# Gram products of a recommendation tower: one sample and a quarter of TensorE's columns per matmul, in place of two samples and half of the columns

## The diff under test

One constant. A Gram matmul took 2 samples (58 weight columns, 52 streamed columns) and wrote 58 PSUM partitions from partition 0 or 64; two of them covered a group of 4 samples. It now takes 1 sample (26 weight columns, 26 streamed columns) and writes 26 partitions from partition 0, 32, 64 or 96; four of them cover the group.

```diff
-HALVES = 2
+HALVES = 4
 JH = J // HALVES                                       # J = 4: was 2, is 1
 GRAM_COLS = JH * NEIGHBOURS                            # was 52, is 26
 GRAM_ROWS = (JH - 1) * SLOT_PITCH + NEIGHBOURS         # was 58, is 26
 HALF_ROWS = JH * SLOT_PITCH                            # was 64, is 32
```

## The computation

```python
e = jnp.stack([tbl_0[ids[:, 0]], ..., tbl_25[ids[:, 25]]], axis=1)      # 2048 x 26 x 128
combined = jnp.concatenate([r_dense_output[:, None, :], e], axis=1)     # 27 vectors
interactions = jnp.einsum('bfd,bgd->bfg', combined, combined)
iu, ju = jnp.triu_indices(27, k=1)
z = jnp.concatenate([r_dense_output, interactions[:, iu, ju]], axis=1)
h = jnp.concatenate([z, r_dense_output], axis=1)                        # 607 columns
h = jnp.maximum(h @ W_top1 + b_top1, 0.0)                               # 607 x 512
h = jnp.maximum(h @ W_top2 + b_top2, 0.0)                               # 512 x 256
y = h @ W_top3                                                          # 256 x 1
```

## Baseline

| | |
|---|---|
| median of 3 runs | 367.44 us (367.35 to 367.66) |
| the profiled execution | 368.09 us, of which the span of the profile is 366.3 us |
| mean granted TensorE clock | 0.995 |
| TensorE matmul (PE) busy | 338.0 us (92%); between 63 and 343 us of the span 39.37 to 39.98 us of every 40 |
| TensorE weight load (PEld) busy | 315.0 us (86%) |
| VectorE (DVE) busy | 240.6 us (66%) |
| ScalarE (ACT) busy | 183.8 us (50%) |
| GpSimd (POOL) busy | 260.1 us (71%) |
| the chain that ended last | POOL 50%, "issue" 17%, PE 16%, DMA 8%, DVE 6% |

### One profiled run, no edit

How to read it: one execution, slowest core, us unless ns; L and a number is a source line. 1 busy time by engine, 2 the same in 40 slices (tenths; PEclk the granted TensorE clock), 3 DMA queues, 4 the chain that set the end, 5 groups by cost and what they waited for, 6 DMA issues and landing times.

```text
span 366.3 us, 9964 instructions
## 1 busy us (share of the span) xinstructions
PE 338.0 (92%) x4022; PEld 315.0 (86%) x4022; DVE 240.6 (66%) x240; ACT 183.8 (50%) x382; POOL 260.1 (71%) x280
## 2 busy tenths in 40 slices
PE   0567879999999999999999999999999999999897
PEld 0566768998899988998899988998899988998786
DVE  7689768957679284947679284947679284953130
ACT  1766874344634545344644545344644544444453
POOL 5777777777777777777777777777777777777320
PEclk9989999999999999999999999999999999999999
DMA  7999693243132522343132512343132522312210
GB/s 157 245 246 249 193 336 92 70 112 127 53 94 60 180 50 62 89 128 108 51 92 58 180 50 63 89 119 117 51 92 57 180 50 57 93 50 58 52 25 0
DMA packets 19256, 38.76 MB, mean 106 GB/s; under 512 B 6767, under 2 KB 9281, under 8 KB 19110
## 3 DMA queue, kind: packets, MB, share of 16 engines
q1 hardware_dynamic: 10406, 20.64, 20.1%
q0 software_dynamic: 8832, 17.88, 18.5%
HBM read 35.36 MB, written 0.01 MB: 97 GB/s over the span
## 4 chain that ended last, share of the span: by engine, by line
POOL 50%; issue 17%; PE 16%; DMA 8%; DVE 6%; ACT 3%; SPq 1%
POOL rows L317 50%; PE x_bank L540 6%; DMA blocks<-tbl 6%; PE g_bank L579 4%; DVE onehot L350 4%; DVE table_lo L340 2%; DMA rows<-tbl,index 1%; PE t_bank L626 1%; PE x_bank L626 1%; ACT features L426 1%; PE t_bank L554 1%; PE g_bank L611 1%; PE x_bank L611 1%; ACT table_hi L407 1%; ACT blocks L438 0%
## 5 line engine op out<-in xcount | busy, mean ns | idle before, releaser
L317 POOL DMA_INDIRECT rows<-tbl,index x272 | 257.5, 947 | 84.9 <-issue 81.4
L350 DVE TENSOR_TENSOR onehot<-ids,row_number 125x2048 fp32r<-125x2048 int32 (+1 forms) x72 | 172.8, 2459 | 14.5 <-PE x_bank L540 14.2
L540 PE MATMUL x_bank<-onehot,table_hi 125*128 125x256 f32 x624 | 158.4, 293 | 21.3 <-DVE table_lo L340 15.4
L540 PE MATMUL x_bank<-onehot,table_lo 125*128 125x256 f32 x624 | 154.4, 287 | 0.0
L540 PEld LDWEIGHTS x_bank<-onehot,table_hi 125*128 125x128 f32 x624 | 121.7, 195 | 25.6 <-issue 23.8
L540 PEld LDWEIGHTS x_bank<-onehot,table_lo 125*128 125x128 f32 x624 | 122.0, 196 | 0.0
L473 ACT ACTIVATE features<-x_bank 128x256 f32<-128x256 f32 x72 | 45.4, 631 | 88.3 <-PE x_bank L540 86.5
L364 DVE COPY blocks<-g_bank 26x208 f32<-26x208 f32 x128 | 46.6, 364 | 61.1 <-PE g_bank L579 43.5
L579 PEld LDWEIGHTS g_bank<-features 128*58 128x58 f32 x2048 | 57.7, 133 | 10.1 <-issue 4.3
L579 PE MATMUL g_bank<-features 128*58 128x52 f32 x2048 | 61.3, 217 | 3.5 <-ACT features L426 1.7
L438 ACT ACTIVATE blocks<-g_bank 26x208 f32<-26x208 f32 x128 | 43.2, 337 | 22.8 <-PE g_bank L579 18.8
(11 more groups left out here) (34 smaller groups left out, 76.7 us busy)
## 6 DMA issues: line engine op xcount, KB each, us to landing
ids<-ids_onehot SPq DMA_DIRECT2D x16, 384.0 KB, 4.8
rows<-tbl,index POOLq DMA_INDIRECT x272, 2.5
blocks<-tbl SPq DMA_DIRECT2D x6, 448.0 KB
ids<-ids_onehot SPq DMA_DIRECT2D x8, 256.0 KB, 4.1
blocks<-tbl SPq DMA_DIRECT2D x3, 560.0 KB
ids<-ids_onehot SPq DMA_DIRECT2D x8, 128.0 KB, 3.2
dense<-dense_t SPq DMA_DIRECT2D x1, 1024.0 KB, 15.2
w1z<-w_pairs SPq DMA_DIRECT2D x1, 768.0 KB, 8.2
```

The costliest lines, as they stand in the source:

```text
L317: pool.indirect_dma_start(out=rows[u][:, n, :], out_offset=None, in_=tables[GATHER_FIELDS[n]], in_offset=bass.IndirectOffsetOnAxis(ap=inde ...
L350: dve.tensor_tensor(onehot[k % ONEHOT_SLOTS][0:KROWS, :, :], ids[0:KROWS, PAIR * k:PAIR * (k + 1)].unsqueeze(1).broadcast_to([KROWS, KTS[k ...
L540: last_mm = pe.matmul(x_bank[k % 2][:, 0:PAIR], table[0:KROWS, kt, :], onehot[k % ONEHOT_SLOTS][0:KROWS, kt, :], start=kt + part == 0, sto ...
```

## Measured

Change in run time: +3.5%.

The changed kernel takes 380.28 us (379.33 to 381.42, 4 runs), where the kernel before took 367.45 us: a ratio of 1.035, 95% interval 1.0319 to 1.038. It is 12.8 us slower. The profiled execution took 380.63 us, with a span of 378.8 us and a mean granted clock of 0.973.

The account below looks back on a forecast made before the run. TensorE was taken to set the pace, with GpSimd's gathers nearly as full. Sixteen tiles at 2.7 us more made +43.6 us, less 1 us of waiting, about +43 us: 410 us forecast, range 374 to 430 us.

Parts of the forecast that it names:

- TensorE's time in the Gram is on the path, and GpSimd's gathers give only about 1 us of slack: Gram, TensorE and gathers: TensorE sets the pace at 41.4 us a pair, gathers need 42.4; TensorE waits 1.0 us for rows.
- A record costs 25.7 ns, at the least 16.7 and at the most 30.1: Quarter-column Gram on TensorE: 25.7 ns per weight load and matmul, 6.6 us a tile; bounds 4.3 and 7.7 us.
- the 43 us: Whole kernel: +43.6 us over sixteen tiles, less the 1 us that TensorE waits, so about +43 us.
- the lower bound: Gram record on TensorE: 10.8 ns for 26 loaded columns plus 5.9 ns fixed, 16.7 ns, giving +6 us in all.
- break-even: Gram on TensorE: with twice the records, each must cost 15 ns for the change to cost nothing.
- a fixed cost per instruction: Gram record on TensorE: 30.1 ns whatever its columns, so 7.7 us a tile and +60 us in all.
- The other reading: Gram record on TensorE: 30.1 ns is 58 loaded columns at 2.4 GHz, 24.2 ns, plus 5.9 ns fixed.
- no row showed a faster pace: Gram on TensorE: no profile row has a pair issued faster than 30 ns, the ground for leaning to cost per instruction.
- Sixteen tiles cost the same, so multiply by sixteen: Gram blocks of all tiles: 2.7 us more in each of sixteen, +43.6 us, nearly all on the path.
- The copies are hidden and stay so: Copies of Gram blocks out of PSUM: two of 364 ns an engine and bank, hidden before and after, adding nothing.
- The way to a faster kernel, a record under 15 ns: Gram weight loads into four quarters overlap fully; only the last tile's block shortens, 366.5 us; chance of faster 0.06.
- The range, 374 to 430 us: Whole kernel time around the forecast of 410 us; chance 0.90 of slower by over 0.2%.

## Review

### Why the prediction was right in its direction and wrong in its size

**The main cause of the 12.8 us: TensorE ran out of instructions.** The quarter-column Gram has twice the instructions for the same work and goes through them twice as fast. Where its code is met for the first time, TensorE stops in the middle of the block until more instructions have been fetched: six stops, 11.8 us, which made the six blocks 10.8 us longer. Most of the rest is the clock, at its lower level after three of them (1.66 us behind the one of 1.97 us, 0.75 us behind the one of 4.42 us); nothing is added in the loop's later passes. That it is the fetching, and neither the matmuls nor the start of the program, rests on these runs: with quarter columns in the loop alone, 12 of the 16 tiles, the kernel took 368.97 us beside 368.02 for the kernel before; with quarter columns in the first and last step alone, 4 tiles, 375.16 us; with TensorE's loop written out, so that all its code is met once, the changed kernel had 16 stops, 21.3 us together, in place of 6 of 11.8 and took 386.7 us (one run), while the kernel before, written out in the same way, stayed at 367.89 us. And in every stop of the changed kernel TensorE goes on 1.20 to 1.59 us after a 16 KB packet of instructions has come.

The sizes fit. A packet holds 128 pairs of weight load and matmul. With half columns these last 3.79 us; with quarter columns 1.9 us (half of 3.87). A packet takes 0.9 to 1.3 us in the stops, and TensorE goes on some 1.4 us after it: about 2.5 us, an estimate that lies between the two. That the sequence is really bound in this way is worked out, not measured. The stop of 4.42 us is the long one because its packet began late, beside the loads of the layers' weights: with these loads moved behind it, it was 1.67 us.

**Step by step.** A record is a recorded pair of weight load and matmul; a tile has 128 of them with half columns and 256 with quarter columns.

- *TensorE's time in the Gram is on the path, and GpSimd's gathers give only about 1 us of slack*: right. Nearly all of what the stops cost came through to the end, and TensorE no longer waits for gathers (1.0 us before).
- *A record costs 25.7 ns, at the least 16.7 and at the most 30.1*: wrong, and this is the step that made the 43 us. In the loop's later passes 256 records take 3.87 us, 15.1 ns each, under the lower bound and right at break-even. Read from the copies, it is more: VectorE's first copies of a bank start about 1.17 us apart, 18.3 ns for each of 64 records. Either way the 30.1 ns of a half-column record was not a fixed cost per instruction, to which the forecast leaned. The other reading, 24.2 ns of loaded columns with 5.9 ns on top, gives the 16.7 ns, between the two measures, and is neither shown nor excluded; one size alone cannot divide a duration into terms. That no row showed a faster pace was no ground to lean to the slow side: no row had a smaller Gram matmul either.
- *Sixteen tiles cost the same, so multiply by sixteen*: wrong. Ten tiles, in the loop's five later passes, cost nothing; six, in code met for the first time, cost everything.
- *What was left out*, put at nothing without a word: the fetching of instructions. It is what cost the time, six stops of 11.8 us. The page before showed queue q8 with 12 packets and 0.2% of the DMA engines' time, and nothing waited for it. A change that doubles the instructions and shortens each should have raised the question how fast they can come.
- *The copies are hidden and stay so*: right in what it cost, not in the waits. TensorE came to wait 2.0 us for them, in six places, where it had hardly waited before; but with a pair of copies cut from 0.74 to 0.53 us these waits fell to 0.5 us and the blocks stayed at 3.87 to 3.90 us.
- *The way to a faster kernel, a record under 15 ns*: the rate came to the edge of it, 15.1 ns, and the block did not get shorter. Where there are no stops the change is worth next to nothing: 41.25 us a pair for 41.37.
- *The range, 374 to 430 us*: the measured 380 us lie in it by luck. Its lower end was sixteen tiles at 16.7 ns a record; the 12.8 us came from six tiles and from something else.
- The Trainium skill ("TensorE: Matmul & The Clock Gate", section "Wait — 56ns, not 53.3ns?") has about 25 ns as the least distance of two matmuls. This trace does not agree, with 15.1 ns between the starts of recorded matmuls over a whole block (18.3 ns by the copies); the measurement decides.

### What to carry to other kernels

Splitting matmuls into smaller ones that run side by side multiplies instructions, and both their pace and their fetching can eat the gain: compare the time that 16 KB of instructions last (here 1.9 or 3.8 us) with what a fetch takes (here about 2.5 us by estimate, and more beside heavy loads). The cost falls on code that is executed for the first time, so look at first passes and written-out steps apart from the later passes of a loop, and do not multiply one tile's cost by the number of tiles. Idle time put down to "issue" in the middle of a run of equal instructions, with a packet of the instruction queue ending just before it ends, is how this looks in a trace.

### What was not expected of the hardware

- The distance of recorded Gram matmuls fell from 30.1 ns (58 loaded, 52 streamed columns) to 15.1 ns (26 and 26), so the same block took 3.8 to 3.9 us in both forms, to the start of the next matmul. The copies tell it otherwise: VectorE's first copies of a bank start 1.15 to 1.19 us apart, in the changed kernel and in the one with shorter copies, and 64 records in that time are 18 ns each, once the first bank is through. The last bank's copies start 4.30 us after the block in the changed kernel (182.29 - 177.99) and 3.90 us after it before (169.09 - 165.19), yet the pairs did not get longer. With the copies excluded, what sets this pace was not isolated.
- In all 16 blocks of the changed kernel with TensorE's loop written out, TensorE went on 1.22 to 1.60 us after the end of an instruction packet. Written out or not mattered little for the kernel before, 367.89 us for 368.02, though it fetched 32 packets in place of 12.
- A fetch suffers from data traffic: the same stop took 4.42 us with the loads of the layers' weights under way (q1 at 70.6%) and 1.67 us without them (6.7%). The packet itself took 1.10 and 0.94 us; it was its start that came 2.8 us later in the block. With the loads moved the kernel took 376.45 us for 380.28.
- The clock did not fall behind each stop, and the length of the stop alone does not tell. In the changed kernel it was at 0.57 over 51 to 58 us, at 0.50 over 65.6 to 69.0 us and at 0.51 over 96.3 to 99.8 us, behind the stops of 4.42, 1.90 and 1.97 us, and up behind those of 0.95, 1.15 and 1.37 us. With the loop written out it fell behind a stop of 0.97 us (0.50 over 64.0 to 67.4 us) and stayed up behind those of 1.94 and 2.14 us in the last step. With quarter columns in the loop alone, stops of 0.93 and 1.20 us, it did not fall.
